# Attention logits from per-head queries and keys on 64 rows, two heads on the two row halves of TensorE

**Profile.** How to read it: one execution, slowest core, us unless ns; L and a number is a source line. 1 busy time by engine, 2 the same in 40 slices (tenths; PEclk the granted TensorE clock), 3 DMA queues, 4 the chain that set the end, 5 groups by cost and what they waited for, 6 DMA issues and landing times.

```text
span 1110.7 us, 13606 instructions
## 1 busy us (share of the span) xinstructions
PE 853.1 (77%) x3950; PEld 643.3 (58%) x3950; DVE 688.3 (62%) x1712; ACT 573.6 (52%) x1115; POOL 297.7 (27%) x492
## 2 busy tenths in 40 slices
PE   6857878897787788787897789876988988284870
PEld 3635655665565566566565566655666777174760
DVE  5458667877777677767677766676774675221224
ACT  0435964785377448654774458543864664031220
POOL 5031023035003502340136003421223153422230
PEclk8679999999999989998999889899999999598895
DMA  8000000000001000300021002100020031345337
GB/s 234 18 1 9 1 1 10 1 20 1 10 2 45 10 1 13 96 10 1 26 65 54 10 27 65 53 0 27 15 78 27 27 92 58 113 129 166 111 100 228
DMA packets 39145, 54.27 MB, mean 49 GB/s; under 512 B 6244, under 2 KB 28430, under 8 KB 39072
## 3 DMA queue, kind: packets, MB, share of 16 engines
q1 hardware_dynamic: 30160, 42.81, 13.2%
q0 software_dynamic: 4672, 8.49, 2.3%
q10 hardware_dynamic: 4240, 2.10, 0.6%
HBM read 41.60 MB, written 17.55 MB: 53 GB/s over the span
## 4 chain that ended last, share of the span: by engine, by line
PE 37%; DVE 19%; issue 18%; ACT 12%; DMA 6%; POOL 6%; SPq 2%; POOLq 0%; DVEq 0%; ACTq 0%
ACT eh L612 5%; PE W L1248 4%; PE W L1240 4%; DVE el L888 4%; PE W L1111 3%; ACT e L610 3%; POOL Xs L551 3%; PE W L1112 3%; PE W L1113 3%; DVE nm L920 3%; DMA fw<-fwd 2%; PE AC L1133 2%; PE AC L1134 2%; DMA Z<-ys,fr 1%; POOL Z L595 1%
## 5 line engine op out<-in xcount | busy, mean ns | idle before, releaser
L888 DVE TENSOR_TENSOR el<-e,eh 128x512 fp32r<-128x512 f32 x384 | 262.2, 694 | 185.2 <-ACT eh L612 172.3
L610 ACT ACTIVATE e<-W 128x512 f32<-128x512 f32 x384 | 234.9, 612 | 174.0 <-PE W L1113 155.5
L612 ACT ACTIVATE eh<-W 128x512 fp32r<-128x512 f32 x384 | 233.7, 608 | 16.3 <-PE Y L1113 10.2
L595 POOL DMA_INDIRECT Z<-ys,fr x80 | 81.7, 1021 | 235.6 <-DVE ys L1043 221.0
L1111 PE MATMUL W<-gh,xh 128*128 128x512 f32 x256 | 116.9, 457 | 29.5 <-DVE qs L932 11.9
L677 ACT ACTIVATE hs<-W,fw 128x256 f32<-128x256 f32 x160 | 65.8, 471 | 126.8 <-PE W L1240 126.8
L551 POOL DMA_INDIRECT Xs<-rows,posu x64 | 67.1, 1049 | 202.3 <-DVE posu L752 185.0
L1240 PE MATMUL W<-fx,fw 128*128 128x256 f32 x320 | 84.4, 411 | 31.4 <-DMA fw<-fwd 28.8
L1133 PE MATMUL AC<-eh,vz 128*128 128x512 f32 x256 | 107.0, 418 | 0.0
L1112 PE MATMUL W<-gl,xh 128*128 128x512 f32 x256 | 106.3, 415 | 0.0
L1113 PE MATMUL W<-gh,xl 128*128 128x512 f32 x256 | 105.5, 412 | 0.0
(11 more groups left out here) (233 smaller groups left out, 1462.0 us busy)
## 6 DMA issues: line engine op xcount, KB each, us to landing
fw<-fwd SPq DMA_DIRECT2D x40, 578.0 KB, 3.9
fr<-Xs SPq DMA_DIRECT2D x40, 130.0 KB, 2.6
fwd<-in_w SPq DMA_DIRECT2D x2, 2048.0 KB, 14.7
vz<-Z SPq DMA_DIRECT2D x8, 512.0 KB, 9.6
xin<-in_xT SPq DMA_DIRECT2D x8, 256.0 KB, 2.6
out<-e ACTq DMA_DIRECT2D x8, 256.0 KB, 5.3
Z<-ys,fr POOLq DMA_INDIRECT x80, 2.7
Xs<-blank SPq DMA_DIRECT2D x9, 130.0 KB, 3.4
```

The costliest lines, as they stand in the source:

```text
L610: a.activation(e[:, es, :], W[:, k, :], fn, scale=scale)
L612: a.activation(eh[:, es, :], W[:, k, :], fn, scale=scale).then_inc(w_read[k], 1)
L888: v.tensor_tensor(el[:, es, :], e[:, es, :], eh[:, es, :], ALU.subtract).then_inc(parts_ready, 1)
```

**Old kernel.**

- median of 3 executions: 1107.23 us (1107.2 to 1112.35)
- profiled execution: its own time / span: 1112.5 us / 1110.7 us
- granted TensorE clock, mean: 0.912
- PE busy, matmuls: 853.1 us (77%), 3950
- PE weight loads: 643.3 us (58%)
- DVE / ACT / POOL busy: 688.3 (62%) / 573.6 (52%) / 297.7 us (27%)
- chain that ended last: PE 37%, DVE 19%, issue 18%, ACT 12%, DMA 6%, POOL 6%

**Reference program.**

```python
# 1: four small attentions (D = 8) over the 512 tokens of each batch, concatenated to 128 channels,
#    then a class token in front (513 tokens)
# 2: sigmoid attention, 8 heads, queries and keys of DK = 64, values of 16 columns of the input itself
q = _split_heads(x @ Wq, HEADS) * SCALE            # SCALE = 64 ** -0.5
k = _split_heads(x @ Wk, HEADS)
v = _split_heads(x, HEADS)
logits = jnp.einsum('bhid,bhjd->bhij', q + rel_content_bias, k)
attn = jax.nn.sigmoid(logits)
out = jnp.einsum('bhij,bhjd->bhid', attn, v)
# 3: mixture of experts, top 2 of 8
probs = jax.nn.softmax(xf @ Wr + br); vals, idx = jax.lax.top_k(probs, K)
h = jax.nn.relu(xf @ W1e + b1e); y = h @ W2e + b2e; acc = acc + cwe[:, None] * y
```

**Change tried.** A head's queries and keys are now made as such. Step qp i makes the queries of heads 2i and 2i+1 in one product over 128 rows of output (head 2i in rows 0 to 63, head 2i+1 in rows 64 to 127), kp i their keys; both are split into high and low parts. A pair of tanh steps then issues six matmuls of 64 rows each, in turn on the lower and upper row half, for one 128-token tile of each of the two heads, into two W slots. Order and placing of the steps, the setup, and buffers follow (xT single, some buffers shared).

```diff
-HEADS = parse("""
-    tk tq g0 g1 tanh0 tanh1 tanh2 tanh3 g2 tanh4 tanh5 tanh6 tanh7 g3 tanh8 tanh9 tanh10 tanh11
-    g4 tanh12 tanh13 tanh14 tanh15 g5 tanh16 tanh17 tanh18 tanh19 g6 tanh20 tanh21 tanh22 tanh23
-    g7 tanh24 tanh25 tanh26 tanh27 tanh28 tanh29 tanh30 tanh31
-""")
+HEADS = parse("tk tq qp0 kp0 qp1 kp1 " + " ".join(
+    " ".join(f"tanh{8 * j + i}" for i in range(8)) + (f" qp{j + 2} kp{j + 2} " if j < 2 else " ") for j in range(4)))
...
+    if s[0] == "tanh":
+        return 2 * LENGTH["tanh"] * (s[1] % 2)
...
-            streams.append((ROUTE + SCHED * (b > 1), b - 1, 0.085, 0.62))
+            streams.append((ROUTE + SCHED * (b > 1), b - 1, 0.135, 0.66))
...
-            streams.append((CLASS, B, 0.64, 0.98))
+            streams.append((CLASS, B, 0.68, 0.98))
...
-                fn, scale = {"exp": (ACT.Exp, float(DQ) ** -0.5), "tanh": (ACT.Tanh, 0.5)}[kind]
+                fn, scale = {"exp": (ACT.Exp, float(DQ) ** -0.5), "tanh": (ACT.Tanh, 0.5 * float(DK) ** -0.5)}[kind]
...
-                elif kind == "g":
+                elif kind == "qp":
                     wait_m(act, s)
-                    wait(act, g_ready, n * H + i)
-                    a.activation(gf[:], M[:], ACT.Identity, bias=u[:, i:i + 1]).then_inc(m_read, 1)
+                    wait(act, qk_ready, n * H + 2 * i)
+                    a.activation(gf[:], M[:], ACT.Identity, bias=bias2[:, i:i + 1]).then_inc(m_read, 1)
+                elif kind == "kp":
+                    wait_m(act, s)
+                    wait(act, qk_ready, n * H + 2 * i + 1)
+                    a.copy(gf[:], M[:]).then_inc(m_read, 1)
...
-                elif kind == "g":
+                elif kind in ("qp", "kp"):
+                    hi, lo = (qh, ql) if kind == "qp" else (kh, kl)
                     wait_m_read(dve, s)
                     if i >= 2:
-                        wait_full(dve, ("tanh", (i - 1) * LT - 1, n))
-                    link(v.tensor_copy(gh[:, i % 2, :], gf[:]))
-                    v.tensor_tensor(gl[:, i % 2, :], gf[:], gh[:, i % 2, :], ALU.subtract).then_inc(g_ready, 1)
+                        wait_full(dve, ("tanh", 8 * (i - 1) - 1, n))
+                    link(v.tensor_copy(hi[:, i % 2, :], gf[:]))
+                    v.tensor_tensor(lo[:, i % 2, :], gf[:], hi[:, i % 2, :], ALU.subtract).then_inc(qk_ready, 1)
...
-                    head, t = divmod(i, LT)
-                    first, last = head % 4 == 0 and t == 0, head % 4 == 3 and t == LT - 1
+                    head, t = i // 8 * 2 + i % 2, i % 8 // 2
+                    first, last = i % (4 * LT) == 0, (i + 1) % (4 * LT) == 0
...
-                elif kind == "g":
-                    three(M[:], (mh[:, i, :], ml[:, i, :]), xa, True, True).then_inc(m_ready, 1)
-                elif kind == "tanh":
-                    h, t = divmod(i, LT)
-                    wait(pe, g_ready, n * H + h + 1)
-                    three(w, (xa[0][:, tile(t)], xa[1][:, tile(t)]), (gh[:, h % 2, :], gl[:, h % 2, :]), True, True
-                          ).then_inc(w_ready, 1)
+                elif kind == "qp":
+                    three(M[:], (wqh[:, tile(i)], wql[:, tile(i)]), xa, True, True).then_inc(m_ready, 1)
+                elif kind == "kp":
+                    three(M[:], (wkh[:, tile(i)], wkl[:, tile(i)]), xa, True, True).then_inc(m_ready, 1)
+                elif kind == "tanh" and i % 2 == 0:
+                    j, t = i // 8, i % 8 // 2
+                    wait(pe, qk_ready, n * H + 2 * (j + 1))
+                    wait_read(pe, ("tanh", i + 1, n), before=1)
+                    for part, (kp, qp) in enumerate(((kh, qh), (kh, ql), (kl, qh))):
+                        for r in range(2):
+                            head = slice(r * DK, (r + 1) * DK)
+                            ins = mm(W[:, slot(("tanh", i + r, n)), :], kp[head, j % 2, tile(t)], qp[head, j % 2, :],
+                                     start=part == 0, stop=part == 2)
+                            if part == 2:
+                                ins.then_inc(w_ready, 1)
                 elif kind == "mix":
                     for k in range(2):
                         wait(pe, t_read[k], n + 1)
```

More of the change, by code:

```diff
@@ L103 @@
 W_SLOTS = {"k": 1, "q": 1, "v": 1, "max": 1, "shift": 1, "norm": 1, "exp": 1, "tanh": 1, "ft": 1, "fu": 2, "fy": 1}
-M_KINDS = ("xT", "tk", "tq", "g", "mix", "yT", "logits", "rank")
+M_KINDS = ("xT", "tk", "tq", "qp", "kp", "mix", "yT", "logits", "rank")
 def parse(text):
@@ L134 @@
 LENGTH = {"k": 2.5, "q": 2.0, "v": 1.5, "max": 0.8, "neg": 2.5, "shift": 3.5, "qshift": 3.0, "exp": 1.2, "norm": 2.0,
-          "ln1": 5.0, "xT": 3.0, "xp": 3.0, "tk": 0.7, "tq": 1.0, "g": 1.0, "tanh": 1.2, "mix": 3.5, "mid": 5.0,
+          "ln1": 5.0, "xT": 3.0, "xp": 3.0, "tk": 0.7, "tq": 1.0, "qp": 1.0, "kp": 1.0, "tanh": 1.2, "mix": 3.5, "mid": 5.0,
           "lnb": 4.0, "yT": 3.0, "logits": 4.0, "topa": 2.5, "topb": 2.5, "topc": 2.5, "topd": 3.0, "rank": 2.0, "pos": 1.5,
@@ L277, in build @@
         ag = sb("ag", [P, 2])
-        biasT = sb("biasT", [DK, H])
+        biasT = sb("biasT", [P, H])
         clsr = sb("clsr", [B, D])
-        clsx = sb("clsx", [B, D])
         hc = sb("hc", [B, D])
-        mh, ml = sb("mh", [P, H, P], F32R), sb("ml", [P, H, P], F32R)
+        clsx = hc
+        wqh, wql = sb("wqh", [P, H * DK], F32R), sb("wql", [P, H * DK], F32R)
+        wkh, wkl = sb("wkh", [P, H * DK], F32R), sb("wkl", [P, H * DK], F32R)
+        bias2 = sb("bias2", [P, H // 2])
         u = sb("u", [P, H])
@@ L285, in build @@
         greph, grepl = sb("greph", [P, P], F32R), sb("grepl", [P, P], F32R)
-        kc = sb("kc", [DK, H])
+        kc, qc = sb("kc", [DK, H]), sb("qc", [DK, H])
         cc = sb("cc", [P, 24])
@@ L300, in build @@
         x = sb("x", [P, LT, D])
-        xT, yT = sb("xT", [P, 2, L]), sb("yT", [P, L])
+        xT, yT = sb("xT", [P, L]), sb("yT", [P, L])
         xh, xl = sb("xh", [P, 2, L], F32R), sb("xl", [P, 2, L], F32R)
@@ L304, in build @@
         gf = sb("gf", [P, L])
-        gh, gl = sb("gh", [P, 2, L], F32R), sb("gl", [P, 2, L], F32R)
+        qh, ql = sb("qh", [P, 2, L], F32R), sb("ql", [P, 2, L], F32R)
+        kh, kl = sb("kh", [P, 2, L], F32R), sb("kl", [P, 2, L], F32R)
         tk, tq = sb("tk", [P, 2, L]), sb("tq", [P, L])
@@ L318, in build @@
         posu = sb("posu", [P, 2, LT], U32)
-        sd = sb("sd", [1, 1024])
+        sd = sb("sd", [1, 5 * EX + NFULL * (EX + 3)])
         sched = sb("sched", [1, 2 * NT], U32)
         beyond = sb("beyond", [1, EX], U32)
-        zc, oc = sb("zc", [B, 2, D]), sb("oc", [B, D])
         fw = sb("fw", [P, FBUF, FW])
@@ L327, in build @@
         hs = sb("hs", [P, 2, FB, TILE])
-        yb = sb("yb", [P, HALF, D])
         ys = sb("ys", [P, 2, HALF, D])
@@ L338, in build @@
         Y = ctx.enter_context(nc.psum_tensor("Y", [P, L], F32))
+        zc, oc = ot[0:B, 0, 0:2 * D].rearrange("p (s d) -> p s d", s=2), AT[0:B, 0, 0:D]
         ident = con[:, C_ID:C_ID + P]
@@ L344, in build @@
         wqT, wkT = (ot[0:DK, 2 * k:2 * k + 2, :].rearrange("p a (h d) -> p (a h) d", d=P) for k in range(2))
-        m32 = (h1[:, 0, :, :], h1[:, 1, :, :])
+        wq32 = h1[:, 0, :, :].rearrange("p t d -> p (t d)")
         FIRST = ((con[:, 0:C_W], A["consts"][:, 0:C_W]), (wqk[:], A["wqk"]), (wv[:], A["wv"]))
         SMALL = ((wqT, A["wqT"]), (wkT, A["wkT"]), (wr[:], A["wr"]), (brb[:], A["brb"]), (ag[:], A["ag"]),
-                 (biasT[:], A["biasT"]), (clsr[:], A["cls"]), (yT[:], A["wk"]), (con[:, C_W:R_W], A["consts"][:, C_W:R_W]))
+                 (biasT[0:DK, :], A["biasT"]),
+                 (biasT[DK:P, :], A["biasT"]), (clsr[:], A["cls"]), (yT[:], A["wk"]), (con[:, C_W:R_W], A["consts"][:, C_W:R_W]))
         first_in, consts_in, xin_ready = sem("first_in"), sem("consts_in"), sem("xin_ready")
@@ L362, in build @@
         x_ready, vz_hi, vz_ready, xp_ready = sem("x_ready"), sem("vz_hi"), sem("vz_ready"), sem("xp_ready")
-        g_ready, ck_ready, col_ready = sem("g_ready"), sem("ck_ready"), sem("col_ready")
+        qk_ready, ck_ready, col_ready = sem("g_ready"), sem("ck_ready"), sem("col_ready")
         row_ready, copy_ready = sem("row_ready"), sem("copy_ready")
@@ L485, in _ @@
                     else:
-                        sp.dma_start(zc[:], Z[2 * L * B:2 * TOK, :].rearrange("(b s) d -> b s d", s=2)).then_inc(z_in[i], 16)
+                        sp.dma_start(zc, Z[2 * L * B:2 * TOK, :].rearrange("(b s) d -> b s d", s=2)).then_inc(z_in[i], 16)
             for k in range(RING):
@@ L648, in _ @@
                     wait_m(act, s)
-                    wait(act, col_ready, n - 1)
-                    a.activation(xT[:, n % 2, :], M[:], ACT.Identity, accum_out=sm[:, S_SX + n % 2:S_SX + n % 2 + 1]
+                    wait(act, col_ready, n)
+                    a.activation(xT[:], M[:], ACT.Identity, accum_out=sm[:, S_SX + n % 2:S_SX + n % 2 + 1]
                                  ).then_inc(m_read, 1)
@@ L685, in _ @@
```

(45 more changed lines are left out.)

**Forecast.** PE was taken as busiest during the heads (37% of the chain), though no engine is full. Pairs save 41 to 82 us of PE; 40 to 60% returns, 16 to 49, most likely 27: 1080 us, range 1048 to 1118.

**After the run.** The edit cost 2.2% of the run time.

The changed kernel takes 1135.37 us (1135.06 to 1139.54) against 1109.21 us of the kernel before: both medians of four executions; a ratio of 1.0218, 95% interval 1.0192 to 1.0244, 2.2% slower. The profiled execution took 1135.54 us, its span is 1133.7 us. A program can also run in a slower state; the times here are medians of fast executions, so one of the four of single tiles on 64 rows (1217.98 us, clock 0.82) is left out.

The account below looks back on a forecast made before the run.

Parts of the forecast that it names:

- The halves run side by side: Logits: passes on opposite row halves overlap, so a pair of tiles needs 0.69 us of passes instead of 1.38.
- The changeover: Logits: PE must empty between half-height and full-height passes, 0.16 us more, twice a pair.
- The sum for the pair of passes: Logits: a pair costs 1.06 us, saving 0.32, or 41 us of PE over 128 pairs; most likely 27 us of time.
- A pair needs two free W slots at once: W slots between PE and the other engines: named as standing against the gain, with no size given.
- The projections: Start of each batch: still 24 matmuls a batch; four projections through the single M bank stand against the gain, unsized.
- The way named for a slower kernel: Logits: halves do not overlap, emptying adds 41 us of PE, half on the chain, so 1128 us; slower given 0.20.

Follow-up runs that it names:

- single tiles on 64 rows: The changed kernel with the pairing undone, each tanh step issuing its own three 64-row passes at its own place: 1206.3 us, ratio 1.0821.

**Why the prediction of a gain was wrong.**

The prediction was 1080 us (1048 to 1118), faster with 0.72; the kernel got slower, 1135.37 us against 1109.21. It added up what a pair saves on PE and gave the pair's other demands no price. From the kernel before to the changed one the runs make a chain (us, medians). Its first step holds several parts of the change together; the last also puts the six passes of a pair in turn (one of the one tile, one of the other) and no longer three and then three, which on 64 rows changes little (with three and then three the kernel took 1136.7 us). In the three rows with full-row passes the logits are two heads' sum, with the same amount of work behind them:

| kernel | time | step |
|---|---|---|
| before | 1109.2 | |
| queries and keys projected, list and buffers of the change, each tile alone with 128-row passes | 1076.9 | -32 |
| the two tiles of a pair side by side in the list | 1107.7 | +31 |
| the pair issued at once, two W slots waited for, three passes and then three | 1160.5 | +53 |
| passes on 64 rows, the halves side by side (the changed kernel) | 1135.4 | -25 |

**The main cause is the pair, not the row halves.** Standing side by side and being issued jointly costs 84 us on full rows (1076.9 to 1160.5). The W tiles pass through four PSUM slots in order. A pair takes two of them at one point of the list, and the steps that used to lie between two tiles (the first attention's max steps, the expert tiles) follow one another between pairs. PE then stands behind DVE: its wait for the two DVE steps that free W slots (nm and qs), ahead of these passes, rises from 12.0 us over 23.8 to 45.3, and ACT, with no tile to read, waits 150.5, 158.5 and then 166.1 us, and 192.1 in the changed kernel. The clock over the heads (80 to 850 us) falls with it, 0.96, 0.95, 0.93, while PE is busy for 658, 635 and 613 us; its share of the 84 us was not measured. How much of the 53 us is the wait for the second slot and how much the new order (both tiles ahead of both uses) was not separated either. In turn on full rows the first tile comes two passes later, which costs another 9 us (1169.4 us); on half rows it does not, and those 9 us are no part of the changed kernel.

Point by point:

- **The halves run side by side: right.** The two passes of a couple start at most about 0.03 us apart, the next couple 0.23 to 0.34 us later. With all passes put on one half the kernel took 1241.5 us, so the overlap is worth 106 us, what it does for the clock (0.875 against 0.827) included. The Trainium skill, TensorEngine Tiling (Array Packing), section Tiling Modes, says that tiles of the array work independently of each other; the trace agrees.
- **The changeover: right in kind, a little larger than estimated.** The estimate was 0.16 us each, one pass waiting for the one before it to end. The trace has two stretched intervals at each side, 0.33 and 0.34 us going in and 0.32 and 0.34 coming out where 0.23 is usual: 0.2 us each. The same section says that a change of tiling mode drains TensorE; the trace agrees, with those 0.2 us.
- **The sum for the pair of passes, 0.32 us a pair, 41 us of PE and 27 us of time: near for what it summed.** A pair with full-height passes on both sides saves 0.28 us (1.56 against 1.84), and 0.46 where PE came out of idle time (from the first pass on 1.23 against 1.69), since there the first interval is long on full rows too; about a third of the pairs are of that kind, so some 43 us over 128 pairs (an estimate from the trace). In time, half height with overlap brings 1160.5 to 1136.7 with three passes and then three, 24 us, and 1169.4 to 1135.4 in turn, 34 us, of which 9 are the delay of the first tile. The clock went from 0.93 to 0.90 in 80 to 850 us; what that took was not measured.
- **"A pair needs two free W slots at once": named and given no price.** This is the step that failed: the term stands at nothing in the sum. Issuing the pair at once, with its wait for two slots, cost 53 us, and putting its tiles side by side, which the prediction did not name, another 31.
- **The projections: counted as neutral in number, their place held against the gain.** The number is neutral, but the changed list with its four projections at the start of a batch and buffers with single full-row tiles were 32 us faster than the kernel before. Which part of them does it was not tried.
- **The way named for a slower kernel, no overlap and 1128 us: the wrong way, near the time by chance.** Without overlap it would have been 1241 us.
- **The clock was not in the sum at all.** Half height lowers it, and strongly where nothing overlaps: with 64-row passes put into the kernel before, same number, order and places, it took 1227.3 us instead of 1108.8, its clock 0.851 instead of 0.912; with tiles one by one in the changed list 1206.3 instead of 1076.9, clock 0.828 instead of 0.922. Of these 118 and 129 us the changeovers can explain most: 0.41 us a tile at the full clock, 105 us over 256 tiles, an estimate, if all of it came back in time. What is left goes with the lower clock, whose share was not measured alone. The changeovers do not account for the clock. The changed kernel and the same one with all passes on the lower half have the same changeovers, and in 80 to 850 us the first has 0.90, the second 0.82; single tiles on 64 rows have twice as many and 0.81. In the changed kernel the two halves work at the same time, and the clock falls less, from the 0.896 of the same list on full rows to 0.875; how much of that is the height and how much the smaller PE work was not separated. The Trainium skill, TensorE: Matmul & The Clock Gate, section What's actually happening, says that a monitor sets the clock by how busy PE has been; here a PE that was busy 92% of 770 us at half height had 0.81, and one busy 85% at full height 0.96, so the measurement says that height counts too. Busy time alone does not tell, as a pass lasts longer at the lower clock.

**What to carry to other kernels.**

Packing two small products onto the row halves pays in PE time only if both are at hand at once, and what makes them so (two output slots, one place in the order) is charged to every other stream that shares the ring: price the pair on full rows first. Here a pair in a ring of four slots cost 84 us and the packing gave back 25. A product on 64 of 128 rows that stands alone is not free either: the same passes cost as many start-to-start intervals, two changeovers of 0.2 us and a part of the clock. A changeover is to be counted over both intervals that it stretches.

**What the hardware showed.**

- Half-height passes that stand alone lower the granted clock although PE is busier: 0.96 to 0.81 over the 770 us of the heads, with PE busy 657.88 us at 128 rows and 704.80 us at 64. With the two halves at work at the same time it was 0.90 in the same stretch, and 0.82 with the same changeovers and one half alone.
- Passes on different row halves need not alternate in the program. With three for the lower half and then three for the upper, the upper half's first started beside the lower half's first, 0.01 us later and 0.3 us ahead of the lower half's second, and the kernel took 1136.7 us instead of 1135.4. The Trainium skill, TensorE: Matmul & The Clock Gate, section The mechanism, says that matmuls start and end strictly in program order; for the starts on two row halves this trace differs, and the measurement decides.
- The changeover between 64-row and 128-row passes stretches two intervals between starts: at the full clock to 0.32 to 0.34 us each where 0.23 is usual, 0.2 us in all, at the lower one to 0.56 and 0.59 where 0.43 is usual, 0.29 us in all.
